# Moving the experts and the output of each chunk into the attention of the next chunk

**Profile.** How to read it: one execution, slowest core, us unless ns; L and a number is a source line. 1 busy time by engine, 2 the same in 40 slices (tenths; PEclk the granted TensorE clock), 3 DMA queues, 4 the chain that set the end, 5 groups by cost and what they waited for, 6 DMA issues and landing times.

```text
span 419.7 us, 13181 instructions
## 1 busy us (share of the span) xinstructions
PE 366.1 (87%) x5519; PEld 278.5 (66%) x5519; DVE 246.0 (59%) x844; ACT 214.5 (51%) x462; POOL 167.8 (40%) x244
## 2 busy tenths in 40 slices
PE   5497999999999999999999899996777999999963
PEld 1275777778677777767677677774665766666642
DVE  3355272745537264562735546271726899999986
ACT  2455546354644645465464454615315666666672
POOL 2044142706325171631505134050003677777761
PEclk9789999999999999999999999998988899999995
DMA  7500000002000000000000000000000000000003
GB/s 260 179 3 0 3 4 2 4 2 76 4 4 2 3 3 2 3 2 3 2 3 2 3 2 3 3 2 2 2 2 1 0 2 2 0 2 2 0 2 100
DMA packets 5074, 7.27 MB, mean 17 GB/s; under 512 B 460, under 2 KB 3736, under 8 KB 5016
## 3 DMA queue, kind: packets, MB, share of 16 engines
q1 hardware_dynamic: 5016, 6.44, 4.9%
HBM read 5.39 MB, written 1.05 MB: 15 GB/s over the span
## 4 chain that ended last, share of the span: by engine, by line
PE 71%; DVE 12%; ACT 11%; issue 3%; DMA 1%; POOL 1%; SPq 0%; DVEq 0%; ACTq 0%
PE ef L325 7%; PE s L351 7%; PE ef L328 7%; PE abcd L285 7%; DVE at L738 6%; PE abcd L287 5%; PE abcd L286 5%; PE abcd L279 5%; PE ef L337 4%; ACT abcd L549 4%; PE abcd L257 4%; PE abcd L231 4%; ACT qx L543 3%; PE abcd L377 2%; PE abcd L366 2%
## 5 line engine op out<-in xcount | busy, mean ns | idle before, releaser
L738 DVE SCALAR_TENSOR_TENSOR at<-abcd,cst 128x1024 f32<-128x1024 f32 x32 | 37.7, 1219 | 72.2 <-ACT abcd L549 72.2
L989 POOL TENSOR_TENSOR ve<-mv,cst 128x1 f32<-128x1 f32 x16 | 3.0, 190 | 190.1 <-DVE mv L785 190.1
L984 POOL TENSOR_TENSOR kf<-k 128x1088 f32<-128x1088 f32 x30 | 66.5, 2238 | 15.6 <-DVE k L750 15.3
L325 PE MATMUL ef<-st,qf 128*64 128x66 f32 x960 | 59.8, 226 | 2.9 <-DVE yn L731 1.7
L328 PE MATMUL ef<-v,at 128*64 128x66 f32 x1024 | 62.0, 226 | 0.0
L325 PEld LDWEIGHTS ef<-st,qf 128*64 128x64 f32 x960 | 52.8, 140 | 9.6 <-issue 7.6
L536 ACT ACTIVATE qf<-abcd,cst 128x1024 f32<-128x1024 f32 x32 | 33.9, 1110 | 43.2 <-PE abcd L257 43.2
L328 PEld LDWEIGHTS ef<-v,at 128*64 128x64 f32 x1024 | 55.0, 141 | 0.1
L729 DVE TENSOR_SCALAR den<-ef 128x8 f32<-128x8 f32 x32 | 5.3, 166 | 66.5 <-PE ef L337 63.5
L630 ACT ACTIVATE prod<-abcd,mix_all 128x128 f32<-128x128 f32 x128 | 35.8, 357 | 11.6 <-PE abcd L287 11.6
L549 ACT ACTIVATE abcd<-abcd,cst 128x1024 f32<-128x1024 f32 x32 | 33.4, 1084 | 13.9 <-PE abcd L279 13.9
(11 more groups left out here) (132 smaller groups left out, 809.9 us busy)
## 6 DMA issues: line engine op xcount, KB each, us to landing
out<-x_all SPq DMA_DIRECT2D x4, 256.0 KB, 2.3
xT_all<-xT SPq DMA_DIRECT2D x1, 768.0 KB, 7.0
w_raw<-w1T SPq DMA_DIRECT2D x1, 768.0 KB, 4.3
w_raw<-w2T SPq DMA_DIRECT2D x1, 768.0 KB, 5.7
w_raw<-wkv SPq DMA_DIRECT2D x1, 640.0 KB, 5.1
wo_sb<-wo SPq DMA_DIRECT2D x1, 512.0 KB, 8.5
wqk_sb<-wqk SPq DMA_DIRECT2D x1, 256.0 KB, 2.8
xT_all<-xT SPq DMA_DIRECT2D x1, 256.0 KB, 3.2
```

The lines of the kernel that those rows point to most:

```text
L325: nc.tensor.matmul(ef[half, p, c:c + VW], qf[k % 2][:, h, half], st[:, h, :], start=first, stop=False, skip_group_check=True)
L738: nc.vector.scalar_tensor_tensor(out=at[:, heads, :], in0=abcd[:, 2 * p:2 * p + 2, :].rearrange("p g (j n) -> p (g j) n", j=4), scalar=1.0 ...
L984: nc.gpsimd.tensor_tensor(out4, here, ahead, ALU.mult).then_inc(kp_ready, 1)
```

**Timings so far.**

| what | value |
|---|---|
| time, median of 3 runs | 423.06 us (420.84 to 423.62) |
| time of the profiled execution | 421.45 us |
| its span | 419.7 us |
| TensorE busy | 366.1 us (87%) |
| VectorE busy | 246.0 us (59%) |
| ScalarE busy | 214.5 us (51%) |
| GpSimd busy | 167.8 us (40%) |
| values of the last chunk taken by ScalarE | 299.42 to 300.72 us |
| chain that ended last | TensorE 71%, VectorE 12%, ScalarE 11% |

**Computes.**

```python
x = layernorm(x + attention(x))          # x: 2048 x 128
x = layernorm(x + ffn(x))
# attention: 16 heads, features f = [1, q/d^(1/4), vec(q q^T)/(sqrt(2) sqrt(d))], d = 16, values of 64
#   A = tril(qf kf^T);  y = A v / (row sums of A + 1e-12);  out = y Wo
# ffn: 12 experts, three routers over xa = x P_w^T; each C = softmax of the top 3 of xa U^T, 0 elsewhere
#   h = gelu(sum_e C1[:, e] * (x W1[e]^T))
#   y = sum_e C2[:, e] * (h W2[e]^T) + C3 b2
```

**Change tried.** Experts and output of chunk c = k - 1 now run inside `chunk(k)`. The softmax of the routing weights is made for each chunk (GpSimd subtracts, picks and scales, ScalarE takes the exponential, VectorE sums and inverts). ScalarE's tables for Exp and Gelu are asked for by name in each chunk. VectorE weighs four experts of a bank in one instruction; the products go to `prod1` and `prod2` in pairs that lie side by side, and one sum over both axes replaces the accumulation and GpSimd's additions. The copy of the keys moves from VectorE (two instructions) to ScalarE (one), the residual of the second sum and the bias share an entry of `prod2`, each chunk's output is scaled by ScalarE and stored by itself. The parts of the first experts' weights are made by ScalarE and VectorE in chunk 0, those of the second by GpSimd.

```diff
+        LAG = 1
+        FIRST_BANKS = [(C, FB, B)] * (NCH - 2) + [(C, DB, B), (B, C, EB)]
+        SECOND_BANKS = [(DB, EB, C)] * (NCH - 2) + [(C, DB, B), (EB, B, DB)]
+        ORDER, ORDER2 = (2, 0, 1), (2, 1, 0)
...
 # TensorE
                 def chunk(k):
-                    n = k + 1
+                    n, c = k + 1, k - LAG
+                    if k:
+                        turn_x1(c)
                     attend(k, 0)          # with route(c) after its first four heads
                     query_features(n)
-                    grow_state(k, 0)
+                    grow_state(k, 0, range(0, 3))
                     attend(k, 1)
+                    if k:
+                        pe.wait_ge(qf_ready, 2 * n + 2)
+                        first(c, 2)
+                        first(c, 0)
                     turn_y(k, 0)
-                    grow_state(k, 1)
+                    turn_y(k, 1)
                     pe.wait_ge(yt_ready, 2 * k + 1)
+                    if k:
+                        pe.wait_ge(prod1_a, c + 1)
+                        pe.wait_ge(prod1_v, 2 * c + 1)
                     query_rest(n)
-                    turn_y(k, 1)
+                    if k:
+                        first(c, 1)
+                    grow_state(k, 0, range(3, HPB))
                     scores(n)
                     project_y(k)
-                    if k:
-                        turn_x1(k - 1)
+                    grow_state(k, 1)
+                    if k:
+                        pe.wait_ge(prod1_v, 2 * c + 2)
+                        turn(c)
                     if n < LAST:
                         keys(n)
...
                     grow_delta(k)
-                    if k:
-                        route(k - 1)
                     values(n, 0)
+                    if k:
+                        bias2(c)
...
                     values(n, 1)
+                    if k:
+                        pe.wait_ge(v_ready, 2 * n + 1)
+                        second(c, 2)
+                        pe.wait_ge(x1_ready, k + 1)
+                        second(c, 1)
+                        pe.wait_ge(dl_ready, k + 1)
+                        second(c, 0)
...
 # ScalarE
                 def chunk(k):
+                    if k:
+                        take_turned_x1(c)
+                        load_table(ACT.Exp)
+                        routing_exp(c)
                     query_squares(n)
+                    if k:
+                        load_table(ACT.Gelu)
...
+                        first_products(c)
+                    take_turned_y(k, 0)
+                    take_turned_y(k, 1)
+                    rest_squares(n)
                     take_state(k, 0)
-                    take_turned_y(k, 0)
+                    score_squares(n, 0)
+                    if k:
+                        gelu(c)
+                    score_squares(n, 1)
+                    if c >= 1:
+                        output(c - 1)
+                    if k:
+                        take_hidden(c)
                     take_state(k, 1)
-                    rest_squares(n)
-                    take_turned_y(k, 1)
-                    score_squares(n, 0)
-                    score_squares(n, 1)
-                    if k:
-                        take_turned_x1(k - 1)
+                    if n < LAST:
+                        take_keys(n)
...
                     take_values(n, 0)
                     take_values(n, 1)
+                    if k:
+                        second_products(c)
...
 # VectorE
+                def scale_unit(prod, u, src, weights):
+                    return nc.vector.tensor_tensor(prod[:, 2 * u:2 * u + 2].rearrange("p a d b -> p a b d"),
+                                                   src[:].rearrange("p (a b d) -> p a b d", a=2, b=2),
+                                                   weights.rearrange("p (a b) -> p a b", b=2).unsqueeze(3).broadcast_to([P, 2, 2, D]),
+                                                   ALU.mult)
+                def first_sum(c):
...
+                    nc.vector.reduce_sum(hsum[:], prod1[:].rearrange("p a d b -> p d a b"), AX_XY).then_inc(hsum_ready, 1)
...
                 def chunk(k):
+                    if k:
+                        take_routes(c)
+                        find_tops(c)
                     normalize(k, 0)
+                    if k:
+                        choose(c)
+                    if c >= 1:
+                        second_sum(c - 1)
+                    if k:
+                        routing_sum(c)
                     normalize(k, 1)
...
+                    if k:
+                        first_mult(c, 0)
+                    if c >= 1:
+                        output_stats(c - 1)
+                    if k:
+                        first_mult(c, 1)
+                        first_sum(c)
                     mask_scores(n, 0)
                     mask_scores(n, 1)
+                    if k:
+                        hidden_low(c)
                     add_residual(k)
-                    if n < LAST:
-                        take_keys(n)
+                    add_delta(k)
                     norm(k)
+                    if k:
+                        add_bias2(c)
...
+                    if k:
+                        second_mult(c, 1)
+                        second_mult(c, 0)
```

More of the change, by code:

```diff
@@ L319, in attend @@
                     for g in (2 * d, 2 * d + 1):
+                        if g == 1 and k:
+                            route(k - LAG)
                         for j in range(4):
@@ new lines, in first, with turn @@
+                def first(c, u):
+                    pe.wait_ge(x1_hi_ready, c + 1)
+                    pe.wait_ge(x1_lo_ready, c + 1)
+                    if c == 0:
+                        pe.wait_ge(w1_lo_ready, NU)
+                    in_parts(FIRST_BANKS[c][u][:], x1_hi, x1_lo, w1_hi, w1_lo, slice(u * EU * D, (u + 1) * EU * D)).then_inc(l1_done, 1)
+                def turn(c):
+                    pe.wait_ge(h_ready, c + 1)
+                    pe.wait_ge(mix_ready, c + 1)
+                    nc.tensor.transpose(FB[:, 2 * P:3 * P], hh[:], ident)
+                    nc.tensor.transpose(FB[0:NE, 3 * P:4 * P], mix_all[:, c, 2, :], ident).then_inc(turned, 1)
@@ L482, in _ @@
[L482 to L495, removed]
@@ L496, in _ @@
[L496 to L510 removed]
+                f, g = LAST - 1, LAST
@@ new lines, in _ @@
+                turn_x1(f)
+                attend(g, 0)
+                pe.wait_ge(v_ready, 2 * g + 2)
+                first(f, 2)
+                pe.wait_ge(prod2_v, 2 * f)
+                pe.wait_ge(prod2_a, f)
+                first(f, 0)
+                attend(g, 1)
+                first(f, 1)
+                pe.wait_ge(z_ready, g)
+                turn_y(g, 0)
+                turn_y(g, 1)
+                pe.wait_ge(yt_ready, 2 * g + 2)
+                project_y(g)
+                turn(f)
@@ new lines, in _ @@
+                bias2(f)
+                pe.wait_ge(prod1_a, f + 1)
+                second(f, 2)
+                pe.wait_ge(prod1_v, 2 * f + 2)
+                second(f, 1)
+                second(f, 0)
+                turn_x1(g)
+                route(g)
+                first(g, 2)
+                pe.wait_ge(prod2_a, f + 1)
+                first(g, 0)
+                pe.wait_ge(prod2_v, 2 * f + 2)
+                first(g, 1)
+                pe.wait_ge(b2_ready, f + 1)
+                turn(g)
@@ new lines, in take_turned_x1, with routing_exp, load_table @@
+                    if k:
+                        act.wait_ge(l1_done, NU * k)
+                    act.wait_ge(x1t_ready, k + 1)
+                    nc.scalar.activation(x1_hi[:], x1T_all[:, k * P:(k + 1) * P], ACT.Copy).then_inc(x1_hi_ready, 1)
+                def routing_exp(c):
+                    act.wait_ge(shifted, c + 1)
+                    nc.scalar.activation(ex[:], ex[:], ACT.Exp).then_inc(exp_ready, 1)
+                loads = [0]
+                def load_table(function):
+                    nc.scalar.activation(table_out[:, loads[0]:loads[0] + 1], table_probe[:], function)
+                    loads[0] += 1
@@ new lines, in expert_weights_high, with first_products @@
+                def expert_weights_high(u):
+                    if u == 0:
+                        act.wait_ge(in_w1, 16)
+                    cols = slice(u * EU * D, (u + 1) * EU * D)
+                    nc.scalar.activation(w1_hi[:, cols], w_raw[:, cols], ACT.Copy).then_inc(w1_hi_ready, 1)
+                def first_products(c):
+                    act.wait_ge(mix_ready, c + 1)
+                    act.wait_ge(l1_done, first_count(c, 2))
+                    if c:
+                        act.wait_ge(hsum_ready, c)
+                    src = FIRST_BANKS[c][2]
+                    for j in range(EU):
+                        last = nc.scalar.activation(prod1[:, EU + j // 2, :, j % 2], src[:, j * D:(j + 1) * D], ACT.Copy,
```

(155 more changed lines are left out.)

450 lines of the change are left out of this document (147 added, 303 removed).

**Outcome.** The kernel now needs 1.3% less time.

The kernel takes 416.32 us (median of 4 runs, 415.11 to 417.55) beside 422.0 us before (a median of 4 there too, with one execution more than in the table above): a ratio of 0.9867, 95% interval 0.9839 to 0.9894. It is faster by 1.3%, and lies 11 us above the upper end of the range given.

A forecast was written before the change was run, and what follows sets the result against it. TensorE was to bound attention at 22.1 us a chunk: values at 300.7 us, 14 chunks longer by 3.9 us make 355, about 34 us of tail gives 389 us; 8 times in 10 between 376 and 405.

The forecast's parts named there:

- the chunk's length: Attention chunk with experts' work moved in: 22.1 us, 3.9 us longer than the 18.18 us before.
- the tail: After attention's values: the last attention, two routings, two passes of experts and the last store add about 34 us.
- TensorE as the limit: In attention TensorE sets the pace: 18.18 us a chunk before, 22 us of TensorE work after.
- 1 us would fill gaps: In an attention chunk, about 1 us of TensorE's added matmuls, transposes and bias falls into its gaps.
- queueing on busy engines: In a chunk, squares, masks and the hidden vector's sum, gelu and turn queue on busy engines; 22.1 us a chunk taken.
- 14 times 3.9: Attention's values, done at 300.7 us before, end at 355 us with 14 chunks longer by 3.9 us.
- The engines beside it: VectorE and ScalarE, each at about 9 us a chunk before, end near 16 to 17 us, under TensorE's 22.
- The feared loop of waits: ScalarE's and VectorE's in-order queues loop: over 24.5 us a chunk, end about 425 us; slower by over 1%: 0.05.

**Why the prediction was wrong.**

**What came out.** The kernel took 416.3 us for 422.0 us; 389 us were forecast. The experts behind the attention's last values shrank from 119.0 to 45.7 us, a gain of 73.3 us; those values came at 367.6 instead of 300.7 us, a loss of 66.9 us. The rest, 6.4 us, is the gain in span. The main cause is TensorE: the experts' matmuls had lain unseen in a stage that VectorE limited, and in attention, which TensorE limits, almost all of their time lengthens the chunk. One chunk took 18.18 us before and 23.15 us after, with TensorE busy for 17.38 and 22.74 us. The forecast failed in three terms of its sum: the chunk's length and the tail were put too short, and the start had no term.

**TensorE as the limit: right.** The prediction let TensorE set a chunk's length. With 12 of a chunk's 18 expert matmuls left out, the chunk fell from 23.15 to 21.45 us and the time to 386.6 us; with both table loads left out it stayed at 23.14 us. The chain of waits pointed at ScalarE for 3.5 us of a chunk (load, products, copy), though TensorE stood still for only 0.27 us at the end of it. ScalarE's products need a bank that TensorE itself finished at 218.43 us; the table load ahead of them had ended at 218.23 us and the routing weights from GpSimd at 217.84 us. A chain names one of several ways that end nearly together; idle time tells whether the limiting engine has any to give.

**The chunk's length: mis-sized.** The prediction took 4.7 us of added TensorE work, of which 1 us would fill gaps, and 0.2 us for queueing on busy engines, hence 3.9 us a chunk and 22.1 us in all. Measured were 5.36 us, and 0.38 us of gaps filled (idle 0.80 before, 0.42 after). No row gave the 1 us; the chain of waits beside it leaves TensorE for 3.6 us a chunk, but TensorE was projecting and turning the attention's y in most of that time: its busy time in the stretch, 17.38 of 18.18 us, had the number. The added work was counted at 0.24 us a matmul; the first matmul of a bank that follows a small matmul took 0.43 us. That much is a reading of busy time: with two such matmuls placed behind their own kind the chunk stayed at 23.1 us. Over the 13 steps from chunk 2 to chunk 15 the kernel lost 63.4 us (298.9 for 235.5 us), 4.9 us each.

**The start: missing.** The sum had no term for it. Chunk 0 now splits the first experts' weights on ScalarE and VectorE, and the transposed row waits for a bank that a late projection uses. The step from chunk 1's query features to chunk 2's took 25.90 instead of 18.77 us, 7.1 us more, though no expert runs in it yet. With the weights moved and the projection in a free bank it took 20.20 us and the kernel 411.3 us. Part of the loss is the clock: after 5 us in which TensorE was busy for 2.5 us, it worked at 0.50, the lower of its two levels, for the next five. This part varies: in another run with the same idle time (first products moved) the clock stayed at 1.00 and the step took 21.7 us, so up to 4 of the 7.1 us are the clock, by estimate. Why it fell in one and not in the other is open. The middle's 63.4 us and the start's 7.1 us together, less 3.6 us that the kernel after saved before the first step and after the last, make the 66.9 us; the prediction had 54.6 (14 times 3.9).

**The tail: mis-sized.** It was put at 34 us and came to 45.7 us in span, 47.5 us in the time of the profiled execution. With 12.6 us for the attention's later end, 13.5 us for the tail account for the way from 389 to that execution's 415.1 us. The largest part was order: the sum and the output of one chunk stood ahead of the routing of the next in VectorE's and GpSimd's queues. Turned around, the tail's way was 5.8 us shorter and the kernel took 410.6 us; about 1.6 us of that is the clock, at which nine second products ran 0.23 us apart instead of 0.43. Routing the last chunk earlier took 1.5 us more off, by the medians of 405.9 and 404.4 us, whose intervals overlap. Another 1.7 us lay in the clock: TensorE had stood still for 3.0 us (5.9 us in the kernel after) before it turned the last hidden row, and the last nine products ran 0.43 us apart; with twelve idle matmuls in that wait they ran 0.23 us apart. The 34 us was a total without a chain of its own under it; how the remaining 4.5 us of the miss divide was not tried.

**The engines beside it: right, with less room than thought.** Both were put at 16 to 17 us of a chunk and measured 16.54 us (VectorE) and 17.06 us (ScalarE). The feared loop of waits, over 24.5 us a chunk, did not close. But it was near: with the experts' products laid in planes of 128 instead of in pairs side by side, the two sums took 2.80 and 3.31 us instead of 1.75 and 2.01 us, the chunk rose to 23.9 us and the time to 435.6 us. An engine busy for 16.5 of 23.2 us had 0.6 us of slack where it counted: so far ahead of TensorE's bank were the routing weights, which wait in VectorE's queue behind the longer sum. That sum grew by 1.30 us and the chunk by 0.7 us. The pairs, which the prediction did not price apart, are what keeps the change faster than the kernel before: without them it is slower than 422 us.

**A better version.** With the start relieved, the tail in its new order, the last chunk routed earlier and twelve idle matmuls ahead of the last products the kernel took 402.7 us, 0.9542 of the kernel before (0.9517 to 0.9568).

**What to carry to other kernels.**

When a stage is moved under another, add up the busy time of the engine that limits the receiving stage, and fill only the idle time that its own records show; the other engine's limit, from which the stage was freed, is not the gain. Then price both ends as chains of their own: in queues kept in order, work of the chunk before that stands ahead of the next chunk's routing lies on the way at its full length once nothing overlaps it (3.8 us here). And before trusting a step on the chain of waits, leave it out: a step whose removal moves nothing had only tied. Last, a stretch with long waits of TensorE can lose microseconds to its clock in one execution and not in the next (25.9 and 21.7 us for the first step here), so a gain at such a place is read from the clock as well as from the time.

**What the runs showed of the hardware.**

The sum over products in pairs took 1753 ns for 1536 elements and 2011 ns for 1792, 1.14 and 1.12 ns an element; in planes of 128 it took 2804 and 3312 ns, 1.83 and 1.85 ns. The Trainium skill, Vector Engine (DVE) Microarchitecture Reference, section "Measured stream behaviour on trn2", states that a port keeps its full rate only while its elements come in runs of at least two adjacent 4-byte words that start on an 8-byte boundary. The trace agrees: pairs cost 1.1 ns an element, single elements 1.8 ns. For another operation, with one source that hops 4 KiB at every element, the same section of the Trainium skill gives 1.73 ns; the sums here, whose source hops 512 bytes, come within 0.12 ns of it.

The table load took 1283 ns in all 31 cases that share its line. The Trainium skill, ScalarE: Activation LUTs, section "What ACT_TABLE_LOAD costs", gives the same 1283 ns and about 1380 ns of drain with it. No such drain is seen here: the squares ended by 216.71 us, the load began at 216.73 us and ended at 218.01 us, and the next activation began at 218.03 us.

In the kernel after, the first of a bank's three matmuls took 0.43 us behind a small matmul and 0.23 us behind one of its own kind; with the bias matmul moved away from between the two banks of values the second bank's first fell to 0.23 us, and the time it had cost came back as a wait of the next bank. What in the change of operand costs the 0.2 us was not tried.
